# Attention and top-2 experts on one core: four of the sixteen weight halves split later, between the paced scatters, and each expert tile waiting for its own expert's halves

## The chip, the core and the metric

The kernel runs on one core of one Trainium2 chip. Five engines run side by side, each with its own instruction stream: TensorE (PE; its weight loads are listed as PEld), VectorE (DVE), ScalarE (ACT), GpSimd (POOL) and SyncE (SP), which only issues transfers here. They meet at semaphores. The metric is the device time of one execution in microseconds (us), as a median over runs; lower is better.

## The reference

The input `x` has 2048 rows of 256. A cross-attention over up to 1601 context rows is added to it, then a top-2 mixture of 8 experts. This part is what the change touches:

```python
scores = jnp.einsum('td,ed->te', xf, gate_w)
probs = jax.nn.softmax(scores.astype(jnp.float32), axis=-1)
weights, idx = jax.lax.top_k(probs, TOP_K)
weights = weights / jnp.sum(weights, axis=-1, keepdims=True)
x1 = jax.nn.silu(jnp.einsum('td,efd->tef', xf, w1))
x3 = jnp.einsum('td,efd->tef', xf, w3)
out_all = jnp.einsum('tef,edf->ted', x1 * x3, w2)
...
x = x + _L0_xattn_ref(_layernorm(x, axis=-1), ctx_1024, ctx_1024, _lenS2, ...)
x = x + _L0_ffn_ref(_layernorm(x, axis=-1), ...)
```

## The kernel before, in words

There is no scheduler: the order on each engine is the order in which its program is written, and semaphores tie the engines together. The first 902 us are attention. The change touches what follows.

**Projection and routing** (`STEPS` loop, 16 row tiles of 128). For each tile PE turns the attention output, multiplies it with the output weights (bias matmul in line 1934, then 24 matmuls in line 1936), DVE adds the residual, normalises, and PE computes the gate logits. Four tiles make a chunk. For each chunk `c` DVE runs `choose(c)` (the two best experts; its comparison stands in line 1733 and reads two operands from SBUF, the core's on-chip memory), `place(c)` (a slot for each row), `shares(c)`, `weigh_low(c)` and `weigh_high(c)` (the two weights of each row). After the last chunk `tables()` makes `owner`, the expert of each of the 39 expert tiles, `scatters` and `tile_row`.

**POOL in that time.** The matmuls take each float32 weight as a bfloat16 high part and a low part. The low parts are made by 16 subtractions, two for each expert (`split_half`, line 1522; operands and result in SBUF), at the start of POOL's program and back to back. Then POOL scatters the normalised rows to their slots in DRAM: each row goes to its lower slot (`scatter_low`, line 1655) and its higher one (`scatter_high`, line 1668). The later high scatters are paced: before each even tile POOL waits until all earlier high scatters have landed. When all have landed it raises `rows_placed`.

**The expert loop**, 39 tiles of 128 rows, sorted by expert, tiles 0 to 38. SP fetches a tile's rows (`load`; there are six buffers, so tile i needs the result of tile i-6 to be stored), ACT makes the bfloat16 high part (`high_x`, line 1610), DVE the low part (line 1851), PE turns both, and for tile j

- `up(mine, 0, j)`, the first product (line 1993, six matmuls), released by the turned rows,
- `turn_hidden(j - 1)`, `up(mine, 1, j)` and the turn of tile j+1,
- `down(before, j - 1)` (line 2015, twelve matmuls), released by ACT's `hT` (line 1619) and DVE's copy.

The expert's number is a value that PE's instruction stream must read from SBUF into a register (`owner_of`, line 2022) before it can form the addresses of `up`. Such a read stands on the stream right behind `down`, and the `up` of the next tile stands behind the read. ACT scales the result (`y_out`, line 1624), and POOL adds it to the output in DRAM with one indirect transfer for each tile (`store`, line 1690), waiting for the landing of the store before it. ACT's order in a tile is `silu`, `hT`, the high part of the hidden rows, `y_out`, `high_x` of the tile after next. DVE makes the hidden rows' low part in `low` (line 1864), again from two operands in SBUF.

Before the loop PE waits for `owner`, runs 24 warm-up matmuls, reads the first owner and waits for all 16 halves (line 2040).

Of the kernel before, what the change touches and what calls it, by code (L numbers as in the profile page):

```python
# [20 lines left out]
I32 = mybir.dt.int32  # L21
U32 = mybir.dt.uint32
ALU = mybir.AluOpType
# [6 lines left out]
E, FF = 8, 512  # L30
# [9 lines left out]
QT = QC // P  # L40
# [7 lines left out]
MT = (2 * S + E * (P - 1)) // P  # L48
# [1294 lines left out]
def experts(nc, sem, made, have):  # L1343
    x, gate, o_dram, out, wo_hi, wo_lo = (have[k] for k in ("x", "gate", "o_dram", "out", "wo_hi", "wo_lo"))
    bias_rows, ones_b, before_b, region = (have[k] for k in ("bias_rows", "ones_b", "before_b", "region"))
    ident, ident_b, eps_col, rank8, cst, x_slots, zeroed = (have[k] for k in (
        "ident", "ident_b", "eps_col", "rank8", "cst", "x_slots", "zeroed"))
    we, we_hi, we_lo, we_loaded = (have[k] for k in ("we", "we_hi", "we_lo", "we_loaded"))
    sb, pb = made
    o_stored = have["o_stored"]  # L1350
    J, OB = H * HD // P, 4
    o_in = sb("o_in", [P, OB, J * P])
    OH = sb("OH", [P, 2, J, P], BF16)
    OL = sb("OL", [P, 2, J, P], BF16)
    YF = sb("YF", [P, 2, DT, P])
    gate_sb = sb("gate_sb", [P, DT, E])
    stats = sb("stats2", [P, 2, 6])
    mv = sb("mv2", [P, 2, 2])
    std = sb("std2", [P, 2])
    rstd = sb("rstd2", [P, 2])  # L1360
    neg_mean = sb("neg_mean", [P, 2])
    shift = sb("shift2", [P, 2])
    logits = sb("logits", [P, ST, E])
    g8 = [sb(f"g8_{i}", [P, QT, E]) for i in range(3)]
    picks = sb("picks", [P, 2, QT, E])
    pick = [picks[:, k] for k in range(2)]
    picked_slots = sb("picked_slots", [P, 2, QT, E])
    top = sb("top", [P, 4, QT])
    ew = sb("ew", [P, 2, 4, QT])
    chosen = sb("chosen", [P, ST, E], BF16)  # L1370
    filled = sb("filled", [P, E, ST])
    tiles = sb("tiles", [P, 4, E])
    tri = sb("tri", [P, E, E])
    slot_of = sb("slot_of", [P, QT, E])
    slot_f = sb("slot_f", [P, 2, QT])
    slot = sb("slot", [P, 2, ST], U32)
    first_low = sb("first_low", [P, 2, 2, QT])
    ew_part = sb("ew_part", [P, 4, QT])
    high_weight = sb("high_weight", [P, ST])
    ended = sb("ended", [1, MT, E])  # L1380
    skipped = sb("skipped", [1, MT, E - 1])
    owner_f = sb("owner_f", [1, MT])
    owner = sb("owner", [1, MT], I32)
    scatters = sb("scatters", [1, MT], I32)
    row_f = sb("row_f", [1, 2, MT])
    tile_row = sb("tile_row", [1, MT], I32)
    x1 = sb("x1", [P, ST, D])
    yrows = sb("yrows", [P, ST, RW])
    x1_stored = sem("x1_stored")
    high_weighted, high_weights_set = sem("high_weighted"), sem("high_weights_set")  # L1390
    scattered_low, scattered_high = [sem(f"scattered_low{c}") for c in range(CH)], sem("scattered_high")
    owner_made, tables_made = sem("owner_made"), sem("tables_made")
    return project_and_mix(nc, sem, made, locals())


def project_and_mix(nc, sem, made, have):
# [19 lines left out]
        "J", "OB", "o_in", "OH", "OL", "YF", "gate_sb", "stats", "mv", "std", "rstd", "neg_mean", "shift"))  # L1416
    out, yrows, we, we_hi, we_lo, we_loaded = (have[k] for k in ("out", "yrows", "we", "we_hi", "we_lo", "we_loaded"))
    ident_b, x_slots, x1_stored = (have[k] for k in ("ident_b", "x_slots", "x1_stored"))
    slot, high_weight, owner, scatters, tile_row = (have[k] for k in ("slot", "high_weight", "owner", "scatters", "tile_row"))
    high_weighted, high_weights_set, scattered_low, scattered_high, owner_made = (have[k] for k in (  # L1420
        "high_weighted", "high_weights_set", "scattered_low", "scattered_high", "owner_made"))
    W3, W2 = DT * FF, 2 * DT * FF
    TURN = 6
    o_stored = have["o_stored"]
    sb, pb = made
# [19 lines left out]
        return slice(c * QT, (c + 1) * QT)  # L1445

    STEPS = ST + 5

    x_in = sb("x_in", [P, TURN, RW])
    x_hi = sb("x_hi", [P, 2, D], BF16)  # L1450
# [196 lines left out]
    def gpsimd(pool):  # L1647
        def scatter_low(c):
            if c == 0:
                pool.wait_ge(zeroed, 16 * CLEARS)  # L1650
            pool.wait_ge(slots_made, 2 * (c + 1))
            pool.wait_ge(low_weighted, c + 1)
            pool.wait_ge(nm_made, QT * (c + 1))
            for t in range(c * QT, (c + 1) * QT):
                pool.indirect_dma_start(x_slots, bass.IndirectOffsetOnAxis(slot[:, 0, t:t + 1], 0),
                                        yrows[:, t, :], None).then_inc(scattered_low[c], 16)

        def set_high(c):
            pool.wait_ge(scattered_low[c], 16 * QT)
            pool.wait_ge(high_weighted, c + 1)  # L1660
            pool.tensor_copy(row_weights[:, batch(c)], high_weight[:, batch(c)]).then_inc(high_weights_set, 1)
            pool.wait_ge(high_weights_set, c + 1)

        def scatter_high(tiles_, paced=False):
            for t in tiles_:
                if paced and t % 2 == 0:
                    pool.wait_ge(scattered_high, 16 * t)
                pool.indirect_dma_start(x_slots, bass.IndirectOffsetOnAxis(slot[:, 1, t:t + 1], 0),
                                        yrows[:, t, :], None).then_inc(scattered_high, 16)

        ids = yrows[:].bitcast(I32)
        pool.tensor_scalar(ids[:, :, D], first_row, partition, None, ALU.add).then_inc(ids_made, 1)
        for n in range(2 * E):
            split_half(pool, n)
        pool.wait_ge(ids_made, 1)
        EARLY = QT + 2
        for c in range(CH - 2):
            scatter_low(c)
            set_high(c)
            scatter_high(range(c * QT, min((c + 1) * QT, EARLY)))  # L1680
        for c in range(CH - 2, CH):
            scatter_low(c)

        def store(i):
            pool.wait_ge(x_tile[i % TURN], 16 * (i // TURN + 1))
            pool.wait_ge(y_made, i + 1 + 2)
            if i >= 1:
                pool.wait_ge(y_stored[(i - 1) % TURN], 16 * ((i - 1) // TURN + 1))
            ids = x_in[:, i % TURN, :].bitcast(I32)[:, D:D + 1]
            pool.indirect_dma_start(out[0], bass.IndirectOffsetOnAxis(ids, 0), y_out[:, i % TURN, :], None,  # L1690
                                    bounds_check=S - 1, oob_is_err=False, compute_op=ALU.add).then_inc(y_stored[i % TURN], 16)

        scatter_high(range(EARLY, 2 * QT), True)
        for c in range(CH - 2, CH):
            set_high(c)
            scatter_high(range(c * QT, (c + 1) * QT), True)
        pool.wait_ge(scattered_high, 16 * ST)
        pool.sem_inc(rows_placed, 1)

        pool.wait_ge(x1_stored, 16 * CH)  # L1700
        for i in range(MT):
            store(i)
        pool.wait_ge(y_stored[(MT - 1) % TURN], 16 * ((MT - 1) // TURN + 1))

    def vector(dve):
# [38 lines left out]
        def shares(c):  # L1744

            mine = ew[:, c % 2]
            dve.wait_ge(exp_made, c + 1)
            then(dve.tensor_scalar(mine[:, 1, :], mine[:, 0, :], 1.0, None, ALU.add))
            then(dve.reciprocal(mine[:, 2, :], mine[:, 1, :]))
            then(dve.tensor_tensor(mine[:, 3, :], mine[:, 0, :], mine[:, 2, :], ALU.mult))  # L1750
# [29 lines left out]
        def tables():  # L1780
# [19 lines left out]
                                          op0=ALU.mult, op1=ALU.add))  # L1800
            dve.tensor_scalar(owner[:], owner_f[:], float(E - 1), None, ALU.min).then_inc(owner_made, 1)
            dve.wait_ge(picked, chain[0])
            dve.tensor_scalar(tile_row[:], row_f[:, 1, :], float(E * S), None, ALU.min).then_inc(tables_made, 1)

        for step in range(STEPS):
            if step in (2 * QT + 1, 3 * QT + 1):
                keep_logits((step - 1) // QT - 2)
            t = step - 3
# [13 lines left out]
            t = step  # L1822
# [16 lines left out]
        weigh_low(2)  # L1839
        keep_logits(3)  # L1840
        choose(3)
        shares(3)
        weigh_high(2)
        place(3)
        weigh_low(3)
        tables()
        weigh_high(3)

        def split_x(i):
# [43 lines left out]
    def tensor(pe):  # L1893
# [126 lines left out]
        def turn(q, tiles_, last):  # L2020
            def owner_of(j):
                return pe.value_load(owner[0:1, bass.ds(q * TURN + j, 1)], min_val=0, max_val=E - 1)

            before, mine = owner_of(0), owner_of(1)
            for j in tiles_:
                up(mine, 0, j, q)
                turn_hidden(j - 1, q)
                up(mine, 1, j, q)
                if not last or j + 1 < tiles_.stop:
                    turn_x(j + 1, q)  # L2030
                down(before, j - 1, q)
                if j + 1 < tiles_.stop:
                    before, mine = mine, owner_of(j + 1)

        pe.sem_inc(down_ready, 2)

        pe.wait_ge(owner_made, 1)
        warm_up(24)
        first = pe.value_load(owner[0:1, 0:1], min_val=0, max_val=E - 1)
        pe.wait_ge(we_split, 2 * E)  # L2040
        turn_x(0)
        up(first, 0, 0)
        up(first, 1, 0)
# [63 lines left out]
```

## Time and profile before

| | |
|---|---|
| median of 3 runs | 1209.99 us (1208.05 to 1210.77) |
| the profiled execution | 1209.23 us |
| its span (first to last instruction) | 1207.4 us |
| busy: PE, DVE, ACT, POOL | 1087.4, 987.3, 730.9, 645.6 us |

The profile is of one execution. Its span is 1.8 us shorter than its own time; these lie around the program. Busy time adds up what an engine works on; it does not count an engine's reads into registers, waits and address arithmetic, which take time on its instruction stream all the same. Times of rows below count from the span's start.

### The profile page before, as it was taken

How to read it: one execution, taken by the hardware profiler on the slowest of the kernel's cores; microseconds unless marked ns; L12 is line 12 of the kernel's file. 1: busy time of each engine (PE TensorE's matmuls, PEld its weight loads, DVE VectorE, ACT ScalarE, POOL GpSimd, SP SyncE). 2: the span in 40 equal slices, each digit the busy share in tenths (PEclk: the TensorE clock that was granted, in tenths of full speed). 3: DMA queues.
4: the chain of work that ended last, by engine and by line, in shares of the span. 5: the costliest groups of instructions: out<-in, count | busy, mean ns of one | idle time of the engine just before them, and what ended most of it. 6: DMA issues, size and time to landing. Idle time of an engine off the chain costs nothing.

```text
span 1207.4 us, 33031 instructions
## 1 busy us (share of the span) xinstructions
PE 1087.4 (90%) x13030; PEld 710.3 (59%) x13030; DVE 987.3 (82%) x1769; ACT 730.9 (61%) x1298; POOL 645.6 (53%) x457
## 2 busy tenths in 40 slices
PE   1479999999999999999999999999999769999995
PEld 1334566566656656656665665666669655566663
DVE  5878999999999999999999999999965874455552
ACT  2636666666666666667666666666655544455552
POOL 1045764674586477368547646844349554333333
PEclk9978999999999999999999999999999879999998
DMA  8034242432424333153242423316565423333330
GB/s 281 0 98 115 79 108 54 105 93 69 104 83 98 90 84 94 50 129 86 69 114 74 109 66 96 87 42 198 198 222 180 139 93 80 54 51 58 54 60 11
DMA packets 104445, 117.01 MB, mean 97 GB/s; under 512 B 47389, under 2 KB 86494, under 8 KB 103006
## 3 DMA queue, kind: packets, MB, share of 16 engines
q1 hardware_dynamic: 91214, 99.74, 29.7%
q0 software_dynamic: 7152, 8.43, 4.1%
q10 hardware_dynamic: 5920, 6.65, 2.0%
q8 instruction: 108, 1.77, 0.6%
q14 instruction: 51, 0.42, 0.1%
HBM read 39.46 MB, written 36.87 MB: 63 GB/s over the span
## 4 chain that ended last, share of the span: by engine, by line
PE 41%; POOL 20%; DVE 14%; issue 9%; ACT 5%; DMA 5%; ACTq 1%; SPq 1%; POOLq 0%; DVEq 0%
POOL prob_lo L1148 7%; DVE part_max L1001 7%; PE ot L1993 7%; POOL by_sin L1129 6%; PE sc L709 4%; PE mx L727 4%; PE sc L710 4%; DVE prob_lo L1013 4%; POOL we L1142 4%; DMA out<-y_out,x_in 3%; PE wp L1936 3%; ACT prob L861 3%; PE pv L756 2%; PE pv L754 2%; PE pv L755 2%
## 5 line engine op out<-in xcount | busy, mean ns | idle before, releaser
L861 ACT ACTIVATE prob<-sc,key_bias 128x512 f32<-128x512 f32 x640 | 404.9, 684 | 150.2 <-PE sc L710 146.0
L1001 DVE TENSOR_REDUCE part_max<-mx 128x1 f32<-128x427 f32 x768 | 417.6, 591 | 37.1 <-PE mx L727 37.1
L1148 POOL TENSOR_TENSOR prob_lo<-prob 128x1024 bf16<-128x1024 f32 x128 | 243.1, 1900 | 229.7 <-ACT prob L861 229.6
L1013 DVE TENSOR_TENSOR prob_lo<-prob 128x1024 bf16<-128x1024 f32 x192 | 277.4, 1445 | 9.8 <-ACT prob L861 6.0
L754 PE MATMUL pv<-VV,prob 128*128 128x65 bf16 x2560 | 268.4, 193 | 2.9 <-POOL prob_lo L1148 2.9
L756 PE MATMUL pv<-VV,prob_lo 128*128 128x65 bf16 x2560 | 269.5, 195 | 0.0
L755 PE MATMUL pv<-VV,prob 128*128 128x64 bf16 x2560 | 268.4, 193 | 0.0
L754 PEld LDWEIGHTS pv<-VV,prob 128*128 128x128 bf16 x2560 | 240.1, 99 | 38.2 <-POOL prob_lo L1148 7.0
L755 PEld LDWEIGHTS pv<-VV,prob 128*128 128x128 bf16 x2560 | 237.8, 98 | 26.4
L727 PE MATMUL mx<-K,Q 128*128 128x427 bf16 x768 | 237.1, 350 | 8.4 <-DVE part_max L1001 4.6
L709 PE MATMUL sc<-Q,K 128*128 128x512 bf16 x640 | 244.1, 381 | 0.0
L710 PE MATMUL sc<-Q,K 65*128 65x512 bf16 x640 | 244.1, 381 | 0.0
L756 PEld LDWEIGHTS pv<-VV,prob_lo 128*128 128x128 bf16 x2560 | 237.8, 97 | 0.0
L1690 POOL DMA_INDIRECT out<-y_out,x_in x39 | 61.6, 1580 | 118.9 <-DMA out<-y_out,x_in 85.7
L727 PEld LDWEIGHTS mx<-K,Q 128*128 128x128 bf16 x768 | 72.8, 98 | 88.5 <-DVE part_max L1001 17.6
L1993 PE MATMUL ot<-we,xT 128*128 x468 | 117.9, 387 | 2.7 <-DVE xT L1855 1.7
L1129 POOL TENSOR_TENSOR by_sin<-q32s,we 128x512 f32<-128x512 f32 (+1 forms) x56 | 98.6, 1761 | 19.6 <-DMA q32s<-q 19.6
L710 PEld LDWEIGHTS sc<-Q,K 65*128 65x128 bf16 x640 | 62.7, 98 | 59.4 <-issue 0.8
L709 PEld LDWEIGHTS sc<-Q,K 128*128 128x128 bf16 x640 | 62.8, 98 | 49.1 <-ACT prob L861 2.3
L1142 POOL TENSOR_TENSOR we<-turned,we 128x512 bf16<-128x512 f32 (+1 forms) x56 | 56.1, 1001 | 58.8 <-ACT we L836 58.8
L1993 PEld LDWEIGHTS ot<-we,xT 128*128 128x128 bf16 x468 | 43.4, 96 | 45.7 <-issue 4.5
L667 PE MATMUL pj<-we 128*128 128x512 bf16 (+1 forms) x336 | 68.1, 339 | 1.2 <-issue 1.2
(208 smaller groups left out, 1481.3 us busy)
## 6 DMA issues: line engine op xcount, KB each, us to landing
expert_inputs<-zeros SPq DMA_DIRECT2D x129, 129.0 KB, 2.7
we<-in_w_exp SPq DMA_DIRECT2D x8, 1536.0 KB, 7.9
Q<-we SPq DMA_DIRECT2D x45, 256.0 KB, 3.7
attention_out<-o_out SPq DMA_DIRECT2D x64, 128.0 KB, 2.0
o_in<-attention_out SPq DMA_DIRECT2D x16, 512.0 KB, 4.2
q32s<-q SPq DMA_DIRECT2D x122, 64.0 KB, 2.0
K<-we SPq DMA_DIRECT2D x48, 160.0 KB, 4.0
VV<-next_v SPq DMA_DIRECT2D x16, 322.5 KB, 3.7
```

What stands on the lines that cost most here:

```text
L709: pe.matmul(sc[n % 2][:], K1[a][:, k], Q1[a][:, q], start=True, stop=False)
L710: pe.matmul(sc[n % 2][:], K2[a][:, k], Q2[a][:, q], start=False, stop=True).then_inc(scores_ready, 1)
L727: ins = pe.matmul(mx[:, bank, 0:pl.width], Q1[a][:, c * QC + qt * P:c * QC + (qt + 1) * P], K1[a][:, k0:k0 + pl.width], start=True, stop=True)
L754: pe.matmul(out, hi_q, VV[a][:, t, HD:VW], start=t == 0 and qt == 0, stop=False, skip_group_check=True)
L755: pe.matmul(out[:, 0:HD], hi_q, VV[a][:, t, 0:HD], start=False, stop=False, skip_group_check=True)
L756: ins = pe.matmul(out, prob_lo[:, s % PRING, j, qt * P:(qt + 1) * P], VV[a][:, t, HD:VW], start=False, stop=t == pl.kt - 1, skip_group_che ...
L861: act.activation(prob[:, s % PRING, j, :], sc[n % 2][:], ACT.Exp, bias=key_bias[:, t:t + 1], scale=HD ** -0.5).then_inc(exp_done, 1)
L1001: dve.tensor_reduce(part_max[:, b_ % 2, qt, h:h + 1], mx[:, pl.part_banks(qt, h)[0]:pl.part_banks(qt, h)[-1] + 1, 0:pl.width], mybir.AxisL ...
L1013: dve.tensor_tensor(prob_lo[:, s % PRING, 0:g, :], prob[:, s % PRING, 0:g, :], hi_half(prob[:, s % PRING, 0:g, :])[:, :, 1::2], ALU.subtra ...
L1129: pool.tensor_tensor(by_sin[:, 0:n], q32s[:, u % 4, 0:n], (ropeq, ropek)[kind][:, 1, cols], ALU.mult).then_inc(sin_done, 1)
L1148: pool.tensor_tensor(prob_lo[:, s % PRING, 0:g, :], prob[:, s % PRING, 0:g, :], hi_half(prob[:, s % PRING, 0:g, :])[:, :, 1::2], ALU.subtr ...
L1993: ins = pe.matmul((p1, p3)[which][:], xT[:, i % 2, h, d, :], w[:, bass.ds(expert, 1), at:at + FF].rearrange("p a c -> p (a c)"), start=n = ...
```

## The change

POOL makes only the first 12 halves (experts 0 to 5) ahead of its scatters. The other four (experts 6 and 7) are made one by one behind the four paced pairs of high scatters of the last two chunks. DVE makes one more table, `split_due` (twice the owner plus two), and PE no longer waits for 16 halves ahead of the loop but in each tile for `split_due` of that tile, which it reads into a register as it reads the owner. On DVE `place(3)` moves ahead of `shares(3)`, and `weigh_high(2)` behind `tables()`.

```diff
+    SPLIT_FIRST = 2 * E - 4
...
-        for n in range(2 * E):
+        for n in range(SPLIT_FIRST):
             split_half(pool, n)
...
             set_high(c)
-            scatter_high(range(c * QT, (c + 1) * QT), True)
+            for t in range(c * QT, (c + 1) * QT, 2):
+                scatter_high((t, t + 1), True)
+                split_half(pool, SPLIT_FIRST + (t - 2 * QT) // 2)
         pool.wait_ge(scattered_high, 16 * ST)
         pool.sem_inc(rows_placed, 1)
...
             dve.wait_ge(picked, chain[0])
+            dve.wait_ge(owner_made, 1)
+            dve.tensor_scalar(split_due[:], owner[:], 2.0, 2.0, ALU.mult, ALU.add).then_inc(owner_made, 1)
...
         choose(3)
+        place(3)
         shares(3)
-        weigh_high(2)
-        place(3)
         weigh_low(3)
         tables()
+        weigh_high(2)
+        dve.wait_ge(high_weighted, 3)
         weigh_high(3)
...
-            before, mine = owner_of(0), owner_of(1)
+            def due_of(j):
+                return pe.value_load(split_due[0:1, bass.ds(q * TURN + j, 1)], min_val=2, max_val=2 * E)
+
+            before, mine, due = owner_of(0), owner_of(1), due_of(1)
             for j in tiles_:
+                pe.wait_ge(we_split, due)
                 up(mine, 0, j, q)
...
                 down(before, j - 1, q)
                 if j + 1 < tiles_.stop:
-                    before, mine = mine, owner_of(j + 1)
+                    before, mine, due = mine, owner_of(j + 1), due_of(j + 1)
...
-        pe.wait_ge(owner_made, 1)
+        pe.wait_ge(owner_made, 2)
         warm_up(24)
         first = pe.value_load(owner[0:1, 0:1], min_val=0, max_val=E - 1)
-        pe.wait_ge(we_split, 2 * E)
+        pe.wait_ge(we_split, pe.value_load(split_due[0:1, 0:1], min_val=2, max_val=2 * E))
```

How this moves instructions is seen in their order. On POOL, at the end of its program, the splits are the rows on `we`, the scatters those on `expert_inputs` (`slot` holds the targets), and the stores those on `out`. In the kernel before:

```order
L1522 TENSOR_TENSOR we<-we 128x1536 x16
L1655 DMA expert_inputs<-yrows,slot 16512x258 x4
...
L1668 DMA expert_inputs<-yrows,slot 16512x258 x2
L1661 COPY yrows<-high_weight 128x4
L1668 DMA expert_inputs<-yrows,slot 16512x258 x4
L1661 COPY yrows<-high_weight 128x4
L1668 DMA expert_inputs<-yrows,slot 16512x258 x4
L1690 DMA out<-y_out,x_in 2048x256 x39
```

In the changed kernel, from the last scatters of the second chunk to the stores:

```order
L1671 DMA expert_inputs<-yrows,slot 16512x258 x2
L1664 COPY yrows<-high_weight 128x4
L1671 DMA expert_inputs<-yrows,slot 16512x258 x2
L1525 TENSOR_TENSOR we<-we 128x1536
L1671 DMA expert_inputs<-yrows,slot 16512x258 x2
L1525 TENSOR_TENSOR we<-we 128x1536
L1664 COPY yrows<-high_weight 128x4
L1671 DMA expert_inputs<-yrows,slot 16512x258 x2
L1525 TENSOR_TENSOR we<-we 128x1536
L1671 DMA expert_inputs<-yrows,slot 16512x258 x2
L1525 TENSOR_TENSOR we<-we 128x1536
L1693 DMA out<-y_out,x_in 2048x256 x39
```

Four of the sixteen splits have left the front and stand behind the last four pairs of scatters, the last one ahead of the first store.

On PE, at the joint between one tile's `down` and the next tile's `up`; `TENSOR_LOAD` is the read into a register, `ISA` are register instructions (limits and addresses). In the kernel before:

```order
L2015 MATMUL yt<-we,hT 128x256 x2
L2022 TENSOR_LOAD owner
L2022 ISA x2
L1993 ISA [waits silu_made,xt_made]
L1993 MATMUL ot<-we,xT 128x512
```

In the changed kernel:

```order
L2023 MATMUL yt<-we,hT 128x256 x2
L2030 TENSOR_LOAD owner
L2030 ISA x2
L2033 TENSOR_LOAD split_due
L2033 ISA x2
L2001 ISA [waits silu_made,xt_made,we_split]
L2001 MATMUL ot<-we,xT 128x512
```

A second read with its two register instructions has come in between the owner's and the first address of `up`, in each of 38 tiles, and `up` waits for one semaphore more.

## Rows read from the trace of the kernel before

**Rows 1.** Timeline of POOL, splits and first scatter: start, length, engine, line [idle before <-releaser]

```profile
904.50 43.32 POOL L1522 TENSOR_TENSOR we<-we 128x1536 bf16<-128x1536 f32 x16
958.61 1.19 POOL L1655 DMA_INDIRECT expert_inputs<-yrows,slot  x1 [10.79 <-ACT yrows L1586]
```

**Rows 2.** Timeline of DVE, the first comparison of two chunks

```profile
938.26 9.61 DVE L1733 TENSOR_TENSOR g<-logits,top 128x32 f32<-128x32 f32 x1
...
964.93 0.19 DVE L1733 TENSOR_TENSOR g<-logits,top 128x32 f32<-128x32 f32 x1
```

**Rows 3.** Timeline of PE, projection steps with a choice between them, and loop start

```profile
939.87 0.27 PE L1934 MATMUL wp<-bias_rows,ones_b 128*128 128x256 bf16 x1
...
953.68 0.42 PE L1934 MATMUL wp<-bias_rows,ones_b 128*128 128x256 bf16 x1
...
966.55 0.27 PE L1934 MATMUL wp<-bias_rows,ones_b 128*128 128x256 bf16 x1
...
971.00 0.27 PE L1934 MATMUL wp<-bias_rows,ones_b 128*128 128x256 bf16 x1
...
1001.91 0.27 PE L1978 MATMUL ot<-ident_b,x_hi 128*128 128x128 bf16 x2 [0.25 <-DVE x_lo L1851]
```

**Rows 4.** Timeline of POOL, last paced scatters and the store of tile 0

```profile
1007.43 1.38 POOL L1668 DMA_INDIRECT expert_inputs<-yrows,slot  x1 [2.55 <-DMA expert_inputs<-yrows,slot]
...
1012.98 1.13 POOL L1668 DMA_INDIRECT expert_inputs<-yrows,slot  x1 [2.71 <-DMA expert_inputs<-yrows,slot]
...
1017.11 1.03 POOL L1668 DMA_INDIRECT expert_inputs<-yrows,slot  x1 [1.74 <-DMA expert_inputs<-yrows,slot]
...
1022.06 1.63 POOL L1690 DMA_INDIRECT out<-y_out,x_in  x1 [2.66 <-ACT y_out L1624]
```

**Rows 5.** Waits of POOL from 1000 us on: us in total, times, longest

```profile
POOL out L1690 <- DMA out<-y_out,x_in: 85.7, 28, 4.8
```

**Rows 6.** Timeline of POOL, the stores of tiles 30 and 38

```profile
1164.54 1.56 POOL L1690 DMA_INDIRECT out<-y_out,x_in  x1 [3.00 <-ACT y_out L1624]
...
1198.36 1.56 POOL L1690 DMA_INDIRECT out<-y_out,x_in  x1 [1.99 <-DMA out<-y_out,x_in]
```

**Rows 7.** Timeline of ACT in the expert loop

```profile
1009.13 0.59 ACT L1619 ACTIVATE hT<-ot 128x512 bf16<-128x512 bf16 x1
...
1029.87 0.59 ACT L1619 ACTIVATE hT<-ot 128x512 bf16<-128x512 bf16 x1
...
1040.51 0.42 ACT L1610 ACTIVATE x_hi<-x_in 128x256 bf16<-128x256 f32 x1 [2.29 <-DMA x_in<-expert_inputs]
...
1158.62 0.47 ACT L1624 ACTIVATE y_out<-yt,x_in 128x256 f32<-128x256 f32 x1 [0.16 <-PE yt L2015]
...
1195.41 0.47 ACT L1624 ACTIVATE y_out<-yt,x_in 128x256 f32<-128x256 f32 x1 [1.73 <-PE yt L2015]
```

**Rows 8.** Timeline of PE, first product of tiles 1, 2, 6, 8 and 38

```profile
1007.08 1.52 PE L1993 MATMUL ot<-we,xT 128*128 x6 [1.07 <-DVE xT L1855]
...
1011.82 1.51 PE L1993 MATMUL ot<-we,xT 128*128 x6
...
1032.38 1.52 PE L1993 MATMUL ot<-we,xT 128*128 x6 [0.24 <-issue]
...
1043.82 1.52 PE L1993 MATMUL ot<-we,xT 128*128 x6 [0.24 <-issue]
...
1186.87 1.51 PE L1993 MATMUL ot<-we,xT 128*128 x6
```

**Rows 9.** Line 2022, PE's reads of the owner: ns min/median/max, first and last start

```profile
L2022 PEldq TENSOR_LOAD <-owner x39: 297/302/577, 1004.1 to 1185.8; - x39
```

**Rows 10.** Line 2022 in 1004 to 1006 us, two reads in succession

```profile
L2022 PEldq TENSOR_LOAD <-owner x2: 301/384/468, 1004.1 to 1004.9; - x2
L2022 PEldq FUSED_REGOPS  x2: 151/154/156, 1004.6 to 1005.3; - x2
```

**Rows 11.** Stretch 1028 to 1046: length, busy PE PEld DVE ACT POOL, PEclk, DMA

```profile
1028.00:1046.00 18.00, 15.81 (x110) 8.76 (x109) 7.69 (x17) 8.41 (x18) 5.71 (x4) 1.00 0.36 60
```

More of the change, by code:

```diff
@@ L1383, in experts @@
     owner = sb("owner", [1, MT], I32)
+    split_due = sb("split_due", [1, MT], I32)
     scatters = sb("scatters", [1, MT], I32)
@@ L1418, in project_and_mix @@
     ident_b, x_slots, x1_stored = (have[k] for k in ("ident_b", "x_slots", "x1_stored"))
-    slot, high_weight, owner, scatters, tile_row = (have[k] for k in ("slot", "high_weight", "owner", "scatters", "tile_row"))
+    slot, high_weight, owner, split_due, scatters, tile_row = (have[k] for k in (
+        "slot", "high_weight", "owner", "split_due", "scatters", "tile_row"))
     high_weighted, high_weights_set, scattered_low, scattered_high, owner_made = (have[k] for k in (
```

## Prediction, made before the changed kernel ran

> **What bounds the kernel now.** I read the chain that ended last first, between the end of attention and the expert loop. It runs along PE's projection steps and there has one odd piece: a DVE comparison of 9.61 us which three chunks on takes 0.19 [rows 2]. I then looked at what else runs in that time. POOL makes its 16 halves in one run of 43.32 us, 2.71 each, from 904.50 to 947.82 [rows 1]; the comparison begins at 938.26 and ends at 947.87, as that run ends [rows 2]. Both read two operands from SBUF, so I take it that DVE waits for POOL's run. The wait is on the path: PE's step with it takes 13.81 us (939.87 to 953.68), the next step with a choice 4.45 (966.55 to 971.00) [rows 3]; and POOL itself, done with its halves, idles 10.79 us until its first scatter [rows 1].
>
> For the expert loop I laid the timelines of POOL, ACT and PE side by side. The chain of waits there names PE for most of the time, but POOL's waits show another bound: nearly every store waits for the landing of the one before, 85.7 us in 28 waits [rows 5]. Where a row names `y_out` as what ended the wait, that had long been made: 1158.62 plus 0.47 is 5.4 us ahead of the store at 1164.54 [rows 6, 7] (tile 30's of both). From 1022.06 to 1198.36 the 39 stores follow at 4.64 us on average [rows 4, 6]. So the loop now ends with a chain of stores that starts at 1022.06. PE follows it at 4.74 us a tile (1007.08 to 1011.82) where nothing holds it [rows 8], only a little behind as the bound.
>
> **The change, part by part.** I keep the times of before, call them shifted, and take the gain off at the end.
>
> *Twelve halves ahead of the scatters.* Twelve of sixteen end at 904.50 + 12 x 2.71 = 937.0, which is 1.3 us before the comparison begins. The wait falls away: 9.61 - 0.19 = 9.42, and by PE's steps 13.81 - 4.45 = 9.36. I take **-9.4**. Behind it everything up to the loop hangs on routing and on scatters that follow it at once, so it moves as a whole. At least it is 0, if DVE waits for something else; more than 9.4 it can't be.
>
> *DVE's reordering and* `split_due`. Three short operations leave the way to the tables, one comes in. PE's warm-up hangs on it, and behind the warm-up PE still waits 0.25 us for `x_lo` [rows 3]. With that cover I charge nothing; without it, one operation as short as those, 0.2.
>
> *Four halves between the scatters.* They lie in waits of POOL for landings: 2.55, 2.71, 1.74 and, ahead of the first store, 2.66 us [rows 4]. Each wait becomes a half of 2.71 and about 0.3 until the next issue: 3.0 - 2.55 + 3.0 - 2.71 + 3.0 - 1.74 + 3.0 - 2.66 = 2.4. So store 0 comes at a shifted 1024.5: **+2.4**. With all hidden it is 0, with nothing hidden 10.8. Behind the last half wait `rows_placed` and the stores; tile 6 and later need a store's landing for their buffer, so their rows come 2.4 later too.
>
> *A second read on PE's stream in each tile.* One read takes 0.30 us [rows 9] and its larger register instruction 0.15 [rows 10]. Where two follow each other, the second begins 0.8 after the first [rows 10]; that first one took 0.47 instead of the usual 0.30, so I take 0.8 - 0.17 = **0.63** for a further read. Bounds are the busy time alone, 0.45, and 0.8. Can PE hide it? Between ACT's `hT` and the next `up` the stream must issue `down`, read, and form addresses. At 1029.87 + 0.59 = 1030.46 `hT` comes late, PE's queue is empty, and `up` begins at 1032.38, after 1.92 us: the stream's own time. In an undisturbed tile it is 1009.72 to 1011.82, 2.10 us [rows 7, 8], as PE is still at `down`. So just 0.18 us is hidden. A tile takes 4.74 + 0.63 - 0.18 = **5.19 us**, and PE, not the stores, sets the loop. PE idles some 9% of it; in 1028 to 1046, where it was busy 15.81 of 18 us, the granted clock stayed 1.00, 2.4 GHz [rows 11], so no matmul gets slower. The wait for the halves itself costs nothing: experts 6 and 7 come late in the sorted tiles.
>
> No row prices a read at more than 0.58. The Trainium skill (DMA: Bandwidth & Descriptors, Latency and other measured facts) puts the floor of such a load at about 600 ns; the rows here say 0.30. By the page each tile would be another 0.3 longer and the sum below about 9 us higher.
>
> **The sum**, shifted. Tile 8's rows come 2.4 later than at 1040.51, where ACT waited 2.29 us for them [rows 7]; its `up` at 1043.82 [rows 8] moves by this and by one read: 1043.8 + 2.4 + 0.6 = 1046.8. PE alone would be there at 1007.08 + 7 x 5.19 = 1043.4, so up to 3.4 us of other delays in the first tiles are covered. 30 tiles of 5.19 bring the last tile's `up` to 1202.5 (1186.87 before). From there to `y_out` it is 1195.41 + 0.47 - 1186.87 = 9.0 as before: 1211.5; 0.3 later comes the last store, 1211.8. Before it stood at 1198.36, since the store ahead had to land. That is +13.4, less 9.4: **+4.0 us**. The profiled execution, 1209.23, becomes 1213.2; the median shown lies 0.8 above it, so I say **1214.0**. At the bounds of the read: 0.45 takes 31 x 0.18 = 5.6 off (-1.6), 0.8 puts 5.3 on (+9.3). The sum is zero at a read of 0.50.
>
> **Rivals.**
>
> *The reads are hidden* and PE keeps 4.74. Then the store chain stays the bound and moves by -9.4 + 2.4 = -7.0: 1202.2. For it: reads use no engine, and busy time counts none. Against it: the 0.18 us of cover. Chance 0.13.
>
> *The reads cost about their busy time*, 0.45 to 0.52, by overlapping with the register instructions of the read before. Then -1.6 to +0.6: 1207.6 to 1210. Against it: the spacing in rows 10. Chance 0.14.
>
> *The moved halves hold up DVE.* If POOL's run blocked the comparison, a half in the loop can block `low` and `split_x`, which also read two operands from SBUF. Up to 2.71 us each, four times, less what the longer tiles cover: PE would be at tile 8 by 1043.4 + 10.8 = 1054.2 at most, 7.4 later than in the sum, so up to 1221. It decides from 3.4 us in all. I expect some 1.5, as each half meets `low` only partly. Chance of a price above 1 us: 0.10.
>
> The Trainium skill (SBUF — State Buffer, Who interferes with whom) says that a DVE instruction with two SBUF inputs and a GpSimd one that reads SBUF lock each other out, and the second waits until the first finishes. The trace agrees on who waits, but the 9.61 us last through four of POOL's instructions in a row, not one of 2.71. By the page's wording only 2.5 of the 9.4 would be explained by POOL, and the sum would be about 11 instead of 4.
>
> *DVE's wait isn't POOL's doing.* Then nothing is gained and all is paid: +13.4, 1222.6. Against it: both end within 0.05 us of each other. Chance 0.03.
>
> **Numbers.** My forecast has the other 0.60. A difference under 0.2%, 2.4 us, can't be told from none in this kernel. Slower by more: nearly all of the forecast (0.56), and the last two rivals, 0.69. Faster by more: the hidden reads, 0.13 and a little of the second, 0.14. Within: the rest, 0.17. The range goes from 1206 to 1221; outside are most of the hidden reads (1202) and the end beyond 1221, together under 0.2.
>
> **What would show it.** In the changed profile: the comparison at 0.2 and no wait of 9 us on PE there; twelve halves ending near 937, the other four as single pieces between scatters; the store of tile 0 near 1022.06 + 2.4 - 9.4 = 1015; a gap of about 0.4 to 0.5 us ahead of each tile's first `up`, with no engine to blame, and 5.2 us from one to the next; stores that from about tile 19 wait for `y_out` instead of a landing. I am wrong if the step from `up` to `up` stays at 4.74 with stores back to back, or if the comparison stays long; and wrong in size if `low` shows waits of several us that add up beyond 3.4.

## The result, and the profile after

The changed kernel takes **1216.19 us** (median of 6 runs, 1214.0 to 1220.09), the kernel before 1211.01 beside it (6 runs, 1208.05 to 1211.52). The ratio is 1.0048, 95% interval 1.0031 to 1.0064: slower by 5.8 us, where +4.0 and 1214.0 were forecast, with a range of 1206 to 1221. The profiled execution is the slowest of the six, 1220.09 us with a span of 1218.2; what belongs to that execution alone is set apart below. Every ratio compares fast executions only; one of `e_constant` (1848.06 us, granted clock 0.56) and one of `e_fourteen` (1412.82 us, 0.75) count in the medians below but not in the ratios.

**The gain is there.** Timelines of POOL and DVE in the changed kernel, columns as in [rows 1]; the rows answer to [rows 1, 2] (an instruction of the kernel before stands some lines further down in the changed one):

```profile
904.28 32.50 POOL L1525 TENSOR_TENSOR we<-we 128x1536 bf16<-128x1536 f32 x12
950.30 1.19 POOL L1658 DMA_INDIRECT expert_inputs<-yrows,slot  x1 [13.53 <-ACT yrows L1589]
```

```profile
939.37 0.19 DVE L1738 TENSOR_TENSOR g<-logits,top 128x32 f32<-128x32 f32 x1
```

Twelve halves end at 936.78, and the comparison takes 0.19 us instead of 9.61. It begins 1.1 us later than in [rows 2], though nothing of the change stands ahead of it; over the twelve profiles of this document its start lies anywhere from 935.8 to 939.4. `up` of tile 1 starts at 998.66 instead of 1007.08 [rows 8], 8.4 us sooner. With the 1.1 that is 9.5, against the predicted 9.4. The other profiles agree: from the start of the comparison to tile 1's `up` it is 68.8 and 69.9 us in the two with sixteen halves ahead, 63.6 with fourteen, 58.6 to 60.0 in the nine with twelve.

**The loop then gives it back, and more.** Timeline of PE: the first product of tile 1, the place where tile 6's rows come late, the first product of tiles 8 and 38:

```profile
998.66 1.52 PE L2001 MATMUL ot<-we,xT 128*128 x6 [1.14 <-DVE xT L1863]
...
1026.09 0.29 PE L1986 MATMUL ot<-ident_b,x_hi 128*128 128x128 bf16 x2 [2.04 <-DVE x_lo L1859]
...
1026.69 1.89 PE L2023 MATMUL yt<-we,hT 128*128 x12 [0.20 <-ACT hT L1622]
1029.16 2.43 PE L2001 MATMUL ot<-we,xT 128*128 x6 [0.58 <-issue]
...
1040.56 1.52 PE L2001 MATMUL ot<-we,xT 128*128 x6 [0.36 <-issue]
...
1199.33 1.53 PE L2001 MATMUL ot<-we,xT 128*128 x6 [0.42 <-issue]
```

Thirty tiles take 1199.33 - 1040.56 = 158.77 us, **5.29 a tile**. In [rows 8] the same thirty took 143.05, 4.77 a tile. Ahead of nearly each `up` stands a gap of 0.3 to 0.7 us that the profile puts down to "issue", that is, to no engine. Below are PE's waits (us in total, times, longest), the busy time in most of the loop (columns as in [rows 11]), and the reads of lines 2030 (owner) and 2033 (due number), columns as in [rows 9]:

```profile
PE ot L2001 <- issue: 14.6, 37, 0.7
...
1040.00:1199.00 159.00, 147.46 (x1082) 88.71 (x1080) 77.19 (x152) 75.21 (x152) 48.63 (x31) 1.00 0.31 49
...
L2030 PEldq TENSOR_LOAD <-owner x39: 297/303/461, 995.6 to 1197.7; - x39
L2033 PEldq TENSOR_LOAD <-split_due x38: 296/301/545, 996.9 to 1198.4; - x38
```

Both reads look alike, 0.30 us each, and neither counts as busy. At the end they stand 0.7 us apart (1197.7, 1198.4). PE sits idle 11.5 of 159 us, 0.38 a tile.

**The stores no longer set the end.** POOL's stores of tiles 18 and 38, ACT's `y_out` of the same tiles, and POOL's waits (compare [rows 5, 6]):

```profile
1105.19 1.56 POOL L1693 DMA_INDIRECT out<-y_out,x_in  x1 [3.72 <-ACT y_out L1627]
...
1209.19 1.56 POOL L1693 DMA_INDIRECT out<-y_out,x_in  x1 [2.27 <-ACT y_out L1627]
```

```profile
1103.89 0.47 ACT L1627 ACTIVATE y_out<-yt,x_in 128x256 f32<-128x256 f32 x1 [0.16 <-PE yt L2023]
...
1207.89 0.47 ACT L1627 ACTIVATE y_out<-yt,x_in 128x256 f32<-128x256 f32 x1 [1.73 <-PE yt L2023]
```

```profile
POOL out L1693 <- ACT y_out L1627: 83.6, 23, 3.9
...
POOL out L1693 <- DMA out<-y_out,x_in: 44.1, 14, 3.6
```

From tile 18 to 38 a store starts 0.83 us after its `y_out` ended: 1103.89 + 0.47 to 1105.19, 1207.89 + 0.47 to 1209.19. Before, tile 30's result lay ready for 5.4 us.

**The moved halves.** POOL's first and last half between scatters and the store of tile 0 (compare [rows 4]), and DVE's `hid` (the hidden rows, one operand from SBUF, the other from PE's result) in tile 0 and `low` (two from SBUF) over all tiles and in tile 2:

```profile
996.63 2.76 POOL L1525 TENSOR_TENSOR we<-we 128x1536 bf16<-128x1536 f32 x1
...
1013.50 2.76 POOL L1525 TENSOR_TENSOR we<-we 128x1536 bf16<-128x1536 f32 x1
1018.17 1.64 POOL L1693 DMA_INDIRECT out<-y_out,x_in  x1 [1.91 <-DMA expert_inputs<-yrows,slot]
```

```profile
997.42 0.69 DVE L1868 TENSOR_TENSOR hid<-act_s,ot 128x512 f32<-128x512 f32 x1 [2.12 <-PE ot L2001]
...
L1872 DVE TENSOR_TENSOR hid_lo<-hid,hid_hi x39: 691/692/2412, 998.8 to 1204.2; 128x512 bf16<-128x512 f32 x39
...
1008.92 2.41 DVE L1872 TENSOR_TENSOR hid_lo<-hid,hid_hi 128x512 bf16<-128x512 f32 x1 [0.36 <-ACT hid_hi L1617]
```

`hid` ran at its 0.69 us within the first half; `low` waited. The store of tile 0 comes 19.5 us after tile 1's `up`; in the kernel before it came 15.0 after. In this execution the last scatter lands 1.9 us after the last half, so tile 6's rows come late, PE waits 2.04 us for `x_lo` (0.69 in the kernel before, at 1030.00), and then `down` takes 1.89 and `up` 2.43 us, against 1.52 each elsewhere.

**The whole of it, from profile to profile.** Up to tile 1's `up` the changed kernel gains 8.4 us; from there to tile 8's it loses 5.2 (41.90 against 36.74), over thirty tiles 15.7; and it gains 1.6 from the last `up` to the last store (9.86 against 11.49), as the stores no longer trail. That is +10.8 for the last store, in the slowest of the executions; the ratio over all of them says +5.8.

### The profile page after: what moved, and what is told of

It reads as the page before. It is cut to its first block, busy times and chain, and to the rows that moved or that the text cites. A ratio compares the mean times of both kernels' runs of the same rounds, so it can differ in the third digit from the quotient of the medians.

```text
span 1218.2 us, 33151 instructions
## 1 busy us (share of the span) xinstructions
PE 1091.5 (90%) x13030; PEld 708.5 (58%) x13030; DVE 985.0 (81%) x1770; ACT 730.9 (60%) x1298; POOL 645.9 (53%) x457
## 4 chain that ended last, share of the span: by engine, by line
PE 43%; POOL 21%; DVE 14%; issue 9%; ACT 5%; DMA 1%; ACTq 1%; SPq 0%; POOLq 0%; DVEq 0%
PE ot L2001 8%; DVE part_max L1001 8%; POOL prob_lo L1148 7%; POOL by_sin L1129 6%; DVE prob_lo L1013 4%; PE sc L709 4%; PE mx L727 4%; PE sc L710 4%; PE wp L1944 4%; POOL we L1142 4%; ACT prob L861 3%; PE pv L754 2%; PE pv L756 2%; POOL o_out L1163 2%; PE pv L755 2%
```

## The experiments

Ten kernels were timed, with 5 to 12 runs each beside 11 to 17 of the kernel before. "Tile" is the mean step from tile 8's first `up` to tile 38's.

| kernel | median, us | ratio to before (95%) | tile, us |
|---|---|---|---|
| changed kernel | 1216.19 | 1.0048 (1.0031 to 1.0064) | 5.29 |
| e_constant | 1203.47 | 0.9941 (0.9922 to 0.9959) | 4.76 |
| e_register | 1203.46 | 0.9949 (0.9931 to 0.9967) | 4.81 |
| e_read_alone | 1224.58 | 1.0116 (1.0099 to 1.0134) | 5.29 |
| e_fourteen | 1204.75 | 0.9965 (0.9944 to 0.9985) | 4.74 |
| e_reads_early | 1202.72 | 0.9939 (0.9919 to 0.9960) | 4.78 |
| e_third_read | 1239.95 | 1.0234 (1.0211 to 1.0256) | 5.97 |
| e_old_order | 1201.51 | 0.9929 (0.9907 to 0.9951) | 4.79 |
| e_stores | 1200.03 | 0.9914 (0.9894 to 0.9935) | 4.83 |
| e_early_old | 1203.06 | 0.9947 (0.9930 to 0.9963) | 4.79 |
| e_stores_early | 1200.49 | 0.9924 (0.9908 to 0.9940) | 4.82 |

### The read taken away

`e_constant` waits on constants:

```diff
-                pe.wait_ge(we_split, due)
+                if j == 6:
+                    pe.wait_ge(we_split, 2 * E)
...
-        pe.wait_ge(we_split, pe.value_load(split_due[0:1, 0:1], min_val=2, max_val=2 * E))
+        pe.wait_ge(we_split, SPLIT_FIRST)
```

> The changed kernel without the second read: PE waits for twelve halves before the loop and for all sixteen at tile 6 (both are constants that fit the tiles of this input). My theory (the read costs PE 0.63 us a tile, and PE sets the loop in the changed kernel): a tile takes 4.7 to 4.8 us on PE again, the chain of stores at 4.64 sets the end, and the kernel ends 7 us ahead of before, ratio 0.994, some 12 us under the changed kernel. Rival one (the loop got slower by other things, such as the halves between the scatters or the clock, and reads are hidden): it stays 3 to 6 us above before, tiles at 5.2. Rival two (a read costs only its busy time): the tile falls by 0.45, to about 4.75, but the time falls by no more than 9 us, to about 3 us under before.

`e_register` keeps the wait of each tile, on `mine * 2 + 2` (before the loop `first * 2 + 2`) in place of `due`.

> The changed kernel, whose PE works the due number of halves out of the owner that it has already read, by two register instructions, instead of reading it from a table. My theory (the price is that of a further read from SBUF, not of a wait on a register): register instructions of about 0.1 us each at most, so the tile takes 4.75 to 4.95 us, and the time lies 5 to 7 us under before, ratio 0.994 to 0.996. Rival (the wait against a register is what costs): 5.2 us a tile and 3 to 6 us above before, like the changed kernel.

Both fall below the kernel before, by 7.1 and 6.2 us, and below the changed kernel by 12 to 13 (by the ratios). PE's first product of tiles 8 and 38 in `e_constant` (142.87 us for thirty), and POOL's waits there:

```profile
1037.62 1.52 PE L2001 MATMUL ot<-we,xT 128*128 x6 [0.25 <-issue]
...
1180.49 1.52 PE L2001 MATMUL ot<-we,xT 128*128 x6
```

```profile
POOL out L1693 <- DMA out<-y_out,x_in: 100.7, 33, 4.2
...
POOL out L1693 <- ACT y_out L1627: 15.4, 5, 3.5
```

The tile is 4.76 and the stores wait for landings again. The wait against a register costs 0.05 a tile at most (4.81 against 4.76); the read was the price. And 7.1 is close to the 7.0 that the prediction gave for a loop still bound by the stores, -9.4 for the comparison and +2.4 for the halves between the scatters.

### The read added, and added once more

`e_read_alone` is the kernel before with an unused third value, `owner_of(j + 1)` once more, in the loop's last line. `e_third_read` is the changed kernel with an unused `due_of(j + 1)` more. Both have one such read more ahead of the loop too.

> The kernel before with one further read of the owner in every tile, whose value nothing uses: sixteen halves ahead of the scatters, no new wait. My theory: the tile goes from 4.74 to 5.2 us on PE, PE passes the chain of stores, and the end comes 10 to 13 us later than before, ratio 1.008 to 1.011. Rival one (reads are hidden behind the matmuls): the same time as before, 4.74 us a tile. Rival two (a read costs its busy time of 0.45): 5 to 8 us later.

> The changed kernel with a third read in each tile, of the table of due numbers once more, whose value nothing uses. My theory: with no cover left, a read costs its full distance on the stream, 0.64 to 0.66 us, so a tile takes 5.29 + 0.65 = 5.9 us, and the time lies 39 x 0.65 = 25 us above the changed kernel's, ratio to before 1.023 to 1.027. Rival (a read costs the 0.52 us that the second one cost, or its busy time of 0.45): 17 to 20 us above the changed kernel, ratio 1.018 to 1.022.

PE in the two (tiles 8 and 38, the waits for "issue"):

```profile
1045.30 1.52 PE L1993 MATMUL ot<-we,xT 128*128 x6 [0.32 <-issue]
...
1204.11 1.52 PE L1993 MATMUL ot<-we,xT 128*128 x6 [0.53 <-issue]
...
PE ot L1993 <- issue: 17.9, 37, 1.0
```

```profile
1040.05 1.53 PE L2001 MATMUL ot<-we,xT 128*128 x6 [1.01 <-issue]
...
1219.04 1.52 PE L2001 MATMUL ot<-we,xT 128*128 x6 [0.99 <-issue]
...
PE ot L2001 <- issue: 39.4, 37, 1.3
```

One unused read alone costs the kernel before 14.0 us (12.0 to 16.2), a little above the 10 to 13 expected: 158.81 / 30 = 5.29 a tile, as in the changed kernel. So neither the halves nor the wait belong to the price. The third read puts (178.99 - 158.77) / 30 = **0.67** us on each tile, the second put 0.52. What lies between, 0.15, is the cover that the second one still found. The ratio of 1.0234 lies in the range of the theory that charges the third in full, but its interval begins at 1.0211, in the rival's range; the tile decides.

### The same two reads, put elsewhere

```diff
+                ahead = (owner_of(j + 1), due_of(j + 1)) if j + 1 < tiles_.stop else (None, None)
                 down(before, j - 1, q)
-                if j + 1 < tiles_.stop:
-                    before, mine, due = mine, owner_of(j + 1), due_of(j + 1)
+                before, (mine, due) = mine, ahead
```

> The changed kernel with the same two reads in each tile, but both issued ahead of the tile's down instead of behind it. My theory, sharpened by the trace of the changed kernel: a read costs only where it stands, at the end of the stream's tile, where PE's queue runs empty; ahead of down the stream waits about 1.1 us for hT in each tile anyway, and 0.65 to 1.1 us of reads fit in. So PE goes back to 4.7 to 4.8 us a tile, the chain of stores sets the end, and the time is 6 to 8 us under before, ratio 0.993 to 0.995, as with the due number worked out in a register. Rival (each read costs its 0.5 us wherever it stands, since the stream's total work sets the tile): 5.2 to 5.3 us a tile and 4 to 7 us above before.

```profile
L2033 PEldq TENSOR_LOAD <-split_due x38: 293/301/357, 994.3 to 1175.0; - x38
...
1033.94 1.52 PE L2001 MATMUL ot<-we,xT 128*128 x6
...
1177.35 1.52 PE L2001 MATMUL ot<-we,xT 128*128 x6
...
1040.00:1175.00 135.00, 134.26 (x1021) 83.65 (x1020) 72.48 (x142) 70.98 (x142) 43.63 (x28) 1.00 0.34 54
```

These are the same reads of 0.30 us, and they cost nothing: 4.78 us a tile against 4.77 in the kernel before, with PE busy in 134.26 of 135 us. The whole kernel takes 13 us less than the changed one. A read ahead of `down` runs while PE still works on the matmuls before; one behind it stands between the arrival of `hT` and the next matmul.

### Who held DVE, and for how long

`e_fourteen` is `e_constant` with `SPLIT_FIRST = 2 * E - 2` and halves only between the last four scatters.

> As the kernel with constant waits, but with fourteen halves in a row ahead of the scatters and two between the last four of them. POOL's row of halves should end near 904.4 + 14 x 2.71 = 942.3, and DVE's comparison begin near 938.3 to 939.4. If DVE is held until POOL's whole row ends, the comparison takes 3 to 4 us (0.19 without, 9.61 behind sixteen); if only until the half that is under way ends, at most 2.7 us, and on average half of that; if POOL isn't what holds it, 9.6 or 0.2. In time: about 3 us over the kernel with twelve halves ahead and constant waits by the first, about 1 by the second, less 1 for two fewer halves between scatters.

POOL's row of halves and DVE's comparison:

```profile
903.79 37.93 POOL L1525 TENSOR_TENSOR we<-we 128x1536 bf16<-128x1536 f32 x14
```

```profile
937.64 4.13 DVE L1739 TENSOR_TENSOR g<-logits,top 128x32 f32<-128x32 f32 x1
```

937.64 + 4.13 = 941.77; the fourteen end at 941.72. More than one half of 2.71 went by, so DVE is held until POOL's row ends. In `e_register`, where the comparison came sooner, it met the end of the twelve, 904.16 + 32.52 = 936.68, with 0.42 us:

```profile
936.29 0.42 DVE L1738 TENSOR_TENSOR g<-logits,top 128x32 f32<-128x32 f32 x1
```

In six of the twelve profiles the comparison begins before POOL's row ends (behind sixteen, fourteen or twelve halves), and each time it ends 0.04 to 0.05 us after it; in the other six it takes 0.19. These rows point to the pair of operands in SBUF: in the kernel before, while POOL was in the same row, DVE's eight additions of the residual, with one operand from PE's result, took 0.40 to 0.42 us each. The last but one of them:

```profile
930.14 0.42 DVE L1817 TENSOR_TENSOR x<-wp,x 128x256 f32<-128x256 f32 x1 [0.38 <-PE wp L1936]
```

In time `e_fourteen` lies 2.9 us above `e_constant` by the ratios, whose intervals overlap; the rows decide here, not the time. By the profiles it is 4.0 later from the comparison to tile 1's `up` (63.6 against 59.6).

### DVE's order, and the place of the four halves

`e_old_order` is `e_register` with DVE's last chunk in the order of before. `e_early_old` is `e_reads_early` with the same.

> The kernel whose due number is worked out in a register, but with DVE's last chunk in the order of before (shares, the high weights of chunk 2, place, the low weights, the tables). My theory: the order is worth nothing, 0 to 0.3 us, so the same time as that kernel, ratio to before 0.994 to 0.996. Rival (the tables were late, and the new order brings the loop forward): up to 2 us slower than that kernel, ratio 0.996 to 0.997, with PE's first up as much later against the start of the projection's last step.

> The changed kernel with both reads ahead of down, and DVE's last chunk in the order of before. My theory (the stores set the end, and the order is worth nothing): the same time as with the reads moved alone, ratio to before 0.993 to 0.995. Rival (the run of the old order, 0.9929 against 0.9949 in two groups of runs, showed a real gain of 2 us): 0.991 to 0.992.

One pair says 2.4 us faster with the old order, the other 1.0 us slower, and the intervals overlap in both: no effect is shown. The profiles agree: from the comparison of the last chunk to tile 1's `up` it is 21.1 to 22.3 us in the eight with the new order and 21.4 to 21.7 in the four with the old one.

`e_stores` is `e_register` with the halves moved again:

```diff
-            for t in range(c * QT, (c + 1) * QT, 2):
-                scatter_high((t, t + 1), True)
-                split_half(pool, SPLIT_FIRST + (t - 2 * QT) // 2)
+            scatter_high(range(c * QT, (c + 1) * QT), True)
...
             store(i)
+            if 8 <= i < 12:
+                split_half(pool, SPLIT_FIRST + i - 8)
```

> The kernel whose due number is worked out in a register, with the four last halves made behind the stores of tiles 8 to 11 instead of between the paced scatters (which suits the tiles of this input, as the first tiles belong to other experts; an input whose first tiles belonged to the last two would wait for ever). My theory: the store of tile 0 comes 15.0 us behind the first up again instead of 17.7 to 17.9, DVE's low is not held up in the first tiles, and the chain of stores ends 2 to 3 us earlier: 9 to 10 us under before, ratio 0.992. Rival one (the first tiles don't matter, the loop is bound by PE's tiles now): the same time as with the halves between the scatters, 0.995. Rival two (four halves in the middle of the chain of stores hold DVE or the stores up there): each delays the stores by up to 2.7 us, so 0 to 10 us later than my theory.

`up` of tile 1 and the store of tile 0:

```profile
996.09 1.52 PE L2001 MATMUL ot<-we,xT 128*128 x6 [1.16 <-issue]
```

```profile
1011.03 1.63 POOL L1693 DMA_INDIRECT out<-y_out,x_in  x1 [2.59 <-ACT y_out L1627]
```

The store stands 14.9 us behind `up` again, as in the kernel before (15.0); with the halves between the scatters it stood 16.8 (`e_constant`) and 17.7 (`e_register`) behind. The time is 10.4 us under before and 4.2 under `e_register`, where 2 to 3 were expected; the intervals of the two just overlap. The halves hold `low` up here too, only later: 3.8 us in all in tiles 11 to 14 (4.1 in the first tiles of `e_register`), and the step from tile 12 to 13 takes 6.11 us. So the gain fits the earlier chain of stores (2.7 us by the store of tile 0), not a DVE that is left alone.

> The kernel with the four halves behind the stores of tiles 8 to 11 and the due number in a register, with its one read of the owner moved ahead of down. My theory (the chain of stores at 4.64 us sets the end now, PE's tile does not): the same as without that move, 9 to 11 us under before, ratio 0.991 to 0.992, tiles at 4.7 to 4.75. Rival (PE's stream still takes part in the bound, since a tile at 4.8 is above the stores' 4.64): 3 to 5 us further down, 0.987 to 0.989.

`e_stores_early` shows no further gain: with the halves there, the place of the one read left no longer matters. The tile stays at 4.82, above the 4.7 to 4.75 expected, but the stores set the end: the last one starts 3.6 us after its `y_out` ended, in `e_stores` 3.5, against the 0.83 of a store that waits for nothing else.

## Why the prediction was right, and where its sizes were off

**The gain of 9.4** was right, and so was its cause: with twelve, fourteen and sixteen halves the comparison ends as POOL's row ends, unless it begins after it. The rival that DVE's wait isn't POOL's has fallen. By the Trainium skill (SBUF — State Buffer, Who interferes with whom) the first of the two instructions keeps the shared port for its whole length and the other waits. The trace agrees that DVE waits, but for longer: 9.61 and 4.13 us are more than the one half of 2.71 that was under way. (That half ended near 939.7 in [rows 2], so by that reading POOL would explain 1.5 us, not the prediction's 2.5.)

**DVE's reordering at nothing** stands: no run shows a price or a gain.

**The four halves at +2.4** on the store of tile 0. The size was right (the four differences of its sum add up to 2.3). Measured against tile 1's `up` it is 1.8 in `e_constant`, 2.7 in `e_register` and 1.0 to 3.0 in four more profiles; the profiled execution of the changed kernel had 4.5, since the last scatter landed late there.

**The halves and `low`.** Here the prediction's own sign of a wrong size showed: it expected some 1.5 us and called itself wrong in size if the waits add up beyond 3.4; they add up to 4.7 in the first tiles of that execution. At most about 1 reaches PE: steps of 5.31, 5.59, 5.95 and 5.22 from tile 1 to tile 5, against 5.29 later. So what DVE loses was taken too small, and that it costs the loop little was right.

**The second read at 0.63, cover 0.18, tile 5.19.** The mechanism was right; this term was mis-sized. A read without cover costs 0.67, the cover is 0.15, and the tile is 5.29: 4.77 + 0.52, where 4.74 + 0.45 was predicted. Over thirty tiles that is 3.1 us more. The two reads of [rows 10], of which the first was a slow one, gave too little once its excess was taken off; and 4.74 was the undisturbed step, while the mean was 4.77 before as well.

**PE passes the stores, from about tile 19**: right, seen from tile 18 on.

**Nothing slows the matmuls**: wrong in the profiled execution. After the wait for tile 6's rows the granted clock fell, to 0.50 (1.2 GHz) in 1028 to 1030; the row of [rows 11] again:

```profile
1028.00:1046.00 18.00, 16.21 (x111) 9.14 (x109) 7.96 (x16) 8.05 (x17) 6.46 (x4) 0.91 0.39 59
```

The lost time by its two rows is 0.37 + 0.91 = 1.3 us. One more of the twelve profiles has such a fall, that of `e_early_old` (0.91 over 1016 to 1034 us, `down` 2.09 instead of 1.52), behind waits of 0.82 and 1.10 us. Tile 6's rows wait for the store of tile 0, so the late scatter and with it the halves are its likely cause; no run tests that, and the other profiles with halves between the scatters lack the fall.

**The sum of that execution.** Predicted for its last store: 1211.8 - 9.4 = 1202.4; measured 1209.19, 6.8 later. Tile 8's `up` came at 1040.56 instead of 1037.4, +3.2 (1.1 of it from before the comparison, the rest from tile 6's late rows and the clock); thirty tiles +3.1; the tail from `up` to store 9.86 instead of 9.3, +0.5, since a store starts 0.83 us after its `y_out` ended, where 0.3 was taken. The other five executions lie 2.6 to 6.1 us lower and have no profile; that they lack most of the first item is likely, not shown. The ratio's +5.8 lies 1.8 above the forecast +4.0, while the read and the tail alone came out 3.6 dearer, which would make +7.6. Its interval, +3.8 to +7.7, just holds that. So either some 1.8 us elsewhere came out cheaper than in the sum, which no run shows, or it is noise; that the number landed so close is in part luck.

The rivals' times were counted from the profiled 1209.23, the forecast from the median 0.8 above it; that changes no verdict on them.

**What stays open**: whether and where the 1.8 us were saved, why the last scatter landed late and the clock fell in this execution, and whether DVE's order has an effect below some 2 us.

## What to carry to other kernels

A value that an engine reads into a register appears in no busy time, yet it stands on the instruction stream; its price is decided by its place. In this kernel 38 reads between the last arrival and the next matmul cost 14 us; ahead of `down`, while PE still had matmuls to work through, they cost nothing; and a value that can be worked out from one already read needs no read at all. So a change that takes 9 us off the front of a program can lose by one line in a loop. Count each new instruction of a stream once for each tile, at the place where the engine's queue is empty.

## What the runs showed of the hardware

A further read from SBUF into a register with its check takes 0.67 us of PE's stream where nothing covers it, though its rows show 0.30 and 0.15. A DVE instruction with two operands from SBUF waited for a whole row of POOL's back-to-back instructions, 9.61 us through four of them, 4.13 through two, while DVE's additions with one operand from PE's result ran on at 0.42; where POOL does something else between its halves, as in the loop, `low` waited for one at most (2.41 us with its own 0.69). And PE's clock can fall in the middle of a busy loop: behind one wait of 2.04 us, six matmuls took 2.43 instead of 1.52 us, with a granted clock of 0.50 for 2 us and 0.91 over 18 us.
